# A fused transformer block on one core: layer normalisation cut into tiles between the score steps, GpSimd's bias additions held back, drains inside its store loop, and weight copies in other places

### What does this kernel compute?

```python
x = x + xcond(layernorm(x), ctx, ctx, tau, delta, Wq, bq, Wk, bk, Wv, bv, Wo, bo)
x = x + ffn(layernorm(x), router_w, router_b, w1, b1, w2, b2)
# xcond: scores = (q k^T) * tau + delta; softmax(scale * scores) v; then Wo, bo
# ffn:   top1 = argmax(softmax(x router_w + router_b)); for its expert only:
#        a, g = split(x w1[e] + b1[e]);  y = (a * sigmoid(g)) w2[e] + b2[e]
```

### What does the change do?

The edits in four groups.

1. **Table of steps.** The normalisation of chunk 2 leaves the stretch ahead of the table and is done one tile per step at (-1, 2) to (-1, 5). The statistics of chunk 3 go from (0, 4) to one tile per step at (-1, 16) to (-1, 19), its normalisation from (0, 6) to one tile per step at (0, 5) to (0, 8). The projections of q start later (`Q_AT`) and their parts stand at other distances. The first turn of maxima is one step later in each chunk.
2. **POOL's order of starting.** Its work on V and K waits until chunk 2 is normalised, its 16 bias additions until chunk 3 is.
3. **Drains.** POOL gets three `drain` instructions: ahead of the store loop, and in it after the stores of items 8 and 14.
4. **Weight copies of the first quarter.** ACT copies the weights of item 1 ahead of `copy_in(0)` and `copy_in(1)`; inside the loop it does `copy_in` and `gates` ahead of its two `move_piece`; DVE's `move_piece` stands three items ahead of the mixed item and no longer two.

```diff
-MAX_AT = ((-1, 20), (0, 1))
+MAX_AT = ((-1, 21), (0, 1))
...
-STATS1_AT = {3: (0, 4)}
-NORM1_AT = {3: (0, 6)}
+STATS1_AT = {3: (-1, 16)}
+NORM1_AT = {2: (-1, 2), 3: (0, 5)}
...
-Q_AT = {1: (-1, 2), 2: (-1, 11), 3: (0, 9)}
-TURN_X, PROJECT_0, PROJECT_1, LESS_HIGH_0, LESS_HIGH_1, LESS_MID_0, LESS_MID_1 = 0, 2, 4, 5, 6, 8, 9
+Q_AT = {1: (-1, 4), 2: (-1, 16), 3: (0, 11)}
+TURN_X, PROJECT_0, PROJECT_1, LESS_HIGH_0, LESS_HIGH_1, LESS_MID_0, LESS_MID_1 = 0, 2, 5, 5, 8, 8, 9
...
+RETIRED_AT = (8, 14)
...
             def add_bo(t):
-                pool.wait_ge(ln1_done, t // TPC + 1)
                 if t == 0:
+                    pool.wait_ge(ln1_done, CHUNKS)
                     pool.wait_ge(s_bo, 16)
...
             power1(2)
 
+            pool.wait_ge(ln1_done, CHUNKS - 1)
             pool.wait_ge(s_v_inputs, 32)
...
-                for chunk in ln_due(c, i, STATS1_AT):
+                for chunk in ln_due(c, i - TPC + 1, STATS1_AT):
                     power1(chunk)
...
             load_b1(QUARTERS - 1, 0)
+            pool.drain()
             for j in range(ITEMS):
...
+                if j in RETIRED_AT:
+                    pool.drain()
             pool.wait_ge(s_out, 16 * SLOT_TILES)
...
             move_w1(0, 0, 0, 0)
+            load_expert(1)
+            move_w1(1, 1, 1, 0)
             copy_in(0)
             copy_in(1)
-            load_expert(1)
-            move_w1(1, 1, 1, 0)
...
+                for n in range(tiles_upto(j + 1), tiles_upto(j + 2)):
+                    copy_in(n)
+                gates(j, j)
                 for ahead, at in ((3, 2), (2, 3)):
                     for task in piece_due(0, j, ahead):
                         load_expert(piece_number(task, at))
                         move_piece(0, task, at, 0)
-                for n in range(tiles_upto(j + 1), tiles_upto(j + 2)):
-                    copy_in(n)
-                gates(j, j)
...
+            def norm1_tile(c, n):
+                if n == 0:
+                    dve.wait_ge(rstd1_done, c + 1)
+                    if c >= 2:
+                        dve.wait_ge(xt_ready, KD * (c - 1))
+                t = TPC * c + n
+                ins = dve.tensor_scalar(xn[:, c % 2, n, :], x_sb[:, t, :], mv1[:, t, 0:1], rstd1[:, t:t + 1],
+                                        ALU.subtract, ALU.mult)
+                if n == TPC - 1:
+                    ins.then_inc(ln1_done, 1)
...
-            norm1(2)
...
-                for chunk in ln_due(c, i, STATS1_AT):
-                    stats1_of(chunk)
-                for chunk in ln_due(c, i, NORM1_AT):
-                    norm1(chunk)
+                for n in range(TPC):
+                    for chunk in ln_due(c, i - n, STATS1_AT):
+                        stats1_tile(chunk, n)
+                        if n == TPC - 1:
+                            means1(chunk)
+                    for chunk in ln_due(c, i - n, NORM1_AT):
+                        norm1_tile(chunk, n)
...
-                for task in piece_due(0, j, 2):
+                for task in piece_due(0, j, 3):
                     load_expert(piece_number(task, 1))
```

More of the change, by code:

```diff
@@ L1525, in split3, with stats1_tile, means1 @@
                 dve.tensor_tensor(low, rest, mid, ALU.subtract).then_inc(signal, 1)
[L1527 to L1530, removed]
+            def stats1_tile(c, n):
+                if n == 0:
+                    dve.wait_ge(s_x[c], 16)
+                step(dve.bn_stats(stats1[:, TPC * c + n, :], x_sb[:, TPC * c + n, :]))
+            def means1(c):
                 settle()
@@ L1534, in stats1_of @@
                 ins.then_inc(ln1_stats, 1)
-            def norm1(c):
[L1537 to L1544, removed]
+            def norm1_tile(c, n):
+                if n == 0:
+                    dve.wait_ge(rstd1_done, c + 1)
[6 more added lines that the diff above has]
+                    ins.then_inc(ln1_done, 1)
+            def stats1_of(c):
+                for n in range(TPC):
+                    stats1_tile(c, n)
+                means1(c)
+            def norm1(c):
+                for n in range(TPC):
+                    norm1_tile(c, n)
             def rest_of_first_q(m):
```

### Where does the old version spend its time?

How to read it: one execution, slowest core, us unless ns; L and a number is a source line. 1 busy time by engine, 2 the same in 40 slices (tenths; PEclk the granted TensorE clock), 3 DMA queues, 4 the chain that set the end, 5 groups by cost and what they waited for, 6 DMA issues and landing times.

```text
span 419.9 us, 8483 instructions
## 1 busy us (share of the span) xinstructions
PE 387.9 (92%) x2828; PEld 279.0 (66%) x2828; DVE 264.7 (63%) x664; ACT 226.9 (54%) x360; POOL 120.1 (29%) x164
## 2 busy tenths in 40 slices
PE   5969789999999899887999999999999999999991
PEld 2745444466565455756977878879788897978870
DVE  4696966777876653873666656566565666656661
ACT  3225547656565466305857656556565564655640
POOL 4082092011010260428887500000000000143432
PEclk9869859999999899969999999999999999999996
DMA  6685494081011465307887505910049000011211
GB/s 219 141 217 111 84 207 171 6 176 69 13 51 54 174 277 170 132 13 227 302 256 235 174 27 189 413 40 12 27 171 420 38 21 25 12 65 47 75 50 38
DMA packets 26165, 54.05 MB, mean 129 GB/s; under 512 B 6726, under 2 KB 16778, under 8 KB 25994
## 3 DMA queue, kind: packets, MB, share of 16 engines
q1 hardware_dynamic: 20954, 41.48, 30.8%
q0 software_dynamic: 3664, 11.19, 8.2%
q10 hardware_dynamic: 1516, 0.99, 1.0%
HBM read 39.20 MB, written 7.01 MB: 110 GB/s over the span
## 4 chain that ended last, share of the span: by engine, by line
PE 77%; DVE 8%; ACT 4%; issue 3%; DMA 2%; ACTq 1%; POOL 1%; SPq 1%; DVEq 0%; POOLq 0%
PE bank L1208 26%; PE bank L1253 12%; PE bank L1232 5%; PE bank L992 4%; PE bank L931 3%; PE bank L1073 3%; PE bank L1260 3%; PE bank L894 3%; PE bank L970 3%; PE bank L982 3%; DVE row_max L1603 2%; PE bank L1048 2%; PE bank L1100 1%; DMA delta_sb<-in_delta_dram 1%; PE bank L870 1%
## 5 line engine op out<-in xcount | busy, mean ns | idle before, releaser
L1208 PEld LDWEIGHTS bank<-slot_io,w_now 128*128 128x128 f32 x1024 | 122.4, 192 | 8.2 <-issue 5.5
L1208 PE MATMUL bank<-slot_io,w_now 128*128 128x128 f32 x1024 | 126.2, 276 | 1.3 <-ACT w_now L1440 0.8
L1872 DVE TENSOR_TENSOR hidden<-bank,b_sb 128x512 f32<-128x512 f32 x64 | 44.2, 691 | 56.3 <-PE bank L1208 56.1
L1440 ACT ACTIVATE w_now<-w_sb 128x1024 f32 x66 | 68.9, 1046 | 10.5 <-issue 10.2
L1453 ACT ACTIVATE gate<-hidden 128x256 f32<-128x256 f32 x76 | 31.6, 415 | 72.4 <-DVE hidden L1872 59.8
L1253 PE MATMUL bank<-w_sb,act_ut 128*128 x256 | 66.9, 384 | 0.0
L1603 DVE TENSOR_REDUCE row_max<-bank 128x3 f32<-128x462 f32 (+1 forms) x96 | 52.9, 579 | 15.4 <-PE bank L931 15.2
L1360 ACT ACTIVATE probs<-bank 128x512 f32<-128x512 f32 x80 | 45.6, 597 | 24.4 <-PE bank L970 14.5
L1253 PEld LDWEIGHTS bank<-w_sb,act_ut 128*128 128x128 f32 x256 | 43.7, 191 | 11.6 <-issue 8.3
L821 POOL DMA_INDIRECT b_lane<-q_parts,lane_row x12 | 11.5, 959 | 111.4 <-DVE hidden L1876 110.2
L699 POOL TENSOR_SCALAR var<-mv 128x1 f32<-128x1 f32 (+2 forms) x18 | 4.2, 233 | 125.2 <-DVE mv L1640 89.6
(11 more groups left out here) (188 smaller groups left out, 534.5 us busy)
## 6 DMA issues: line engine op xcount, KB each, us to landing
w_sb<-in_weights_dram SPq DMA_DIRECT2D x32, 768.0 KB, 6.6
q_stack<-q_split SPq DMA_DIRECT2D x18, 256.0 KB, 5.0
rows<-row_buf SPq DMA_DIRECT2D x17, 256.0 KB, 2.1
x_sb<-in_x_dram SPq DMA_DIRECT2D x4, 512.0 KB, 5.3
b_sb<-in_b_dram SPq DMA_DIRECT2D x1, 1024.0 KB, 7.2
k_stack<-k_split SPq DMA_DIRECT2D x12, 77.0 KB
q_stack<-q_split ACTq DMA_DIRECT2D x6, 128.0 KB, 3.2
q_stack<-q_split SPq DMA_DIRECT2D x6, 128.0 KB, 3.9
```

The source lines that it names most:

```text
L1208: ins = pe.matmul(h_ps[ring(j)][:, P * m:P * (m + 1)], w1_now[:, ring(j), k, P * m:P * (m + 1)], slot_io[:, tile, P * k:P * (k + 1)], star ...
L1440: act.activation(w1_now[:, ring(j), :, :].rearrange("p k n -> p (k n)"), w_sb[:, bass.ds(buffer + experts[number], 1), 0:KD * 2 * HQ].rear ...
L1872: dve.tensor_tensor(hidden[:, ring(j), :, :], h_ps[ring(j)][:, :].rearrange("p (m n) -> p m n", n=P), b1_now.to_broadcast([P, HIDDEN_BLOCK ...
```

### What were the times without the change?

| | us |
|---|---|
| runs, median (lowest, highest) | 420.94 (418.73, 421.57) |
| the profiled execution's own time | 421.68 |
| its span, first to last instruction | 419.9 |
| mean granted TensorE clock | 0.952 |
| busy PE, DVE, ACT, POOL | 387.9, 264.7, 226.9, 120.1 |

### Did it help?

The kernel now needs 2.4% less time.

The changed kernel takes 409.28 us (408.36 to 411.61, four runs) against 420.0 of the kernel before in the same group of runs: ratio 0.9755, 95% interval 0.9727 to 0.9783. Forecast was 408.5. Its profiled execution took 411.61 with a span of 409.8, against 421.68 and 419.9: 10.1 us less, where the sum had said 12.4.

A forecast was written before the change was run, and what follows sets the result against it. PE bounds the looped quarters at full clock; slack lay in attention up to 78 us, the experts' first quarter and the end. 6.3 + 1.9 + 4.2 = 12.4 us off the median 420.94 gives 408.5, range 405.5 to 415.

The forecast's parts named there:

- the first two terms: Steps of attention up to 47 us, 0.4 us less, and steps (0, 0) to (0, 11), 7.6 us less.
- the last two: First quarter of the experts, 1.9 us less, and the end of the program, 4.2 us less.
- Up to 47 us: Table of steps up to 47: last maxima at 47.0, not 47.4, so 0.4 us less, between 0 and 2.9.
- the failed step: POOL starts some 6.3 us later; its products are first asked for near 46, so under about 8 us late costs nothing.
- the walk: Adding up step durations up to 47 us: DVE's first maxima come 2.9 us sooner, its last only 0.4 us sooner.
- Steps (0, 0) to (0, 11): Main term: if the clock stays up, DVE sets the pace; 9.4 for 17.0 us, 7.6 less; at half speed 2.2.
- rival (a): The clock falls at the same place anyway, over part or all of twelve steps: costs 1.7 to 5.4 us; chance 0.20.
- Steps (0, 12) to (0, 23): Bound by PE, these steps also get the moved projection of 1.72 us: 1.7 us more.
- First quarter: Experts' first quarter: PE's waits for ACT's and DVE's weight copies, 0.8 and 1.1, both go: 1.9 us less, bounds 0.8 to 2.3.
- The end: POOL's closing drain costs 0.08 us per transfer since the last drain; with earlier drains 4.2 us less, bounds -4.3 and +1.3.
- (b): Drain cost isn't by transfer; inner drains are fixed costs or do nothing: 4.2 to 5.5 us missing, 412.7 to 414; chance 0.15.
- (d): Drains wait in the store loop; over 1% slower from 10.3 us per drain, about 425; chance 0.04.

### Why the prediction came out as it did

**Total.** Right in direction and size; the profiled execution missed the sum by 2.3 us, 3.0 lost in the first two terms and 0.6 gained in the last two. That the median came as close as 0.8 (409.28 for 408.5) is in part luck: the other runs had a clock of 0.975 to 0.983, the profiled one 0.971, and the forecast stood on 420.94 where the kernel before had 420.0 in the group of the result. The gain itself was 10.7 for 12.4, and 8.1 when measured again.

**Up to 47 us: the failed step.** "The price is nothing while it is less than about 8 us late" was wrong. POOL's V was 5.8 us later (31.08 for 25.28), within the 8 given. The split of c = -1 was even done 3.1 us earlier than before (43.49 for 46.61), so the whole 2.9 of the earlier start was kept up to there, where the walk had kept 0.4. But what POOL issues last is a transfer, and I counted its instruction and not its way: 7.67 us from issue to landing. Its successor, the score of (0, 0), was moved earlier by the same change, so the cover of 8 us shrank from both ends. The measured term is 0.3 us more for 0.4 less. What it cost in the end is less sure: PE waits 3.0 to 3.7 us, the traces give back 0.1 to 1.6 of it when the wait is gone, and the 3.4 of the medians has the later falls of the clock in it.

**Steps (0, 0) to (0, 11): right mechanism, clock wrong.** At full clock, which only the empty matmuls gave, the stretch takes 9.8 to 10.2 us, forecast 9.4. I held it for likelier that the clock stays up, since PE's work ahead of 48.6 counted 2.9 of 3.4 us. The wait for the ones took that away, and even without this wait it fell; rival (a) happened, with 2.6 (12.0 for 9.4) of its 1.7 to 5.4 us. The tiles of chunk 3 were 0.40 each and POOL's bias additions started at 56.44 behind them, as said. The maxima of (0, 23) were done at 74.8 and not near 72; with the ones early at 72.9.

**Steps (0, 12) to (0, 23).** +1.7 forecast, +1.6 measured, the same in every kernel with the new table (15.0 to 15.2 us).

**Holding POOL back.** The sum took the tiles at 0.34 as a gain. The tiles were short (0.32 from their start to the next instruction's), but in executions with a low clock (0.77 and 0.76 over the stretch) it is not shorter, 10.01 against 9.75, since DVE was not the bound; at full clock it was 8.12. The rule of the Trainium skill ("SBUF — State Buffer", section "SBUF: two separate sides", an exclusive lock between the two engines) fits three of the four tiles beside POOL, 0.71 to 0.92 us for 0.40; one took 0.44.

**First quarter.** 1.9 forecast, 2.3 in the trace and 2.0 with the copies alone; both waits gone, nothing late in their place.

**The end.** 4.2 forecast, 4.4 measured, and the cost by transfer hit at a point that had not been seen (1.77 for 1.85). Wrong were the inner drains: 0.9 and 0.7 forecast, 3.0 and 3.1 measured, and 5.0 for 3.3 (by the recorded rule, with the 36 transfers ahead of it, 3.1). They seem to contain the wait for the transfer just issued (2.4 us to landing for a store in the median), which I allowed only as an aside; no run tries that apart. It cost nothing, as the aside said: the store behind is late, the last is not. Rivals (b) and (d) fell. The sentence of the Trainium skill in "VectorE: DVE Perf Modes", section "The DRAIN you can't avoid" (some 12 ns on all engines) would have given no gain here; POOL's 375, 1768 and 4729 ns contradict it.

### What carries over to other kernels?

When an engine is held back, follow its last product to its landing, transfers under load included, and set that against the consumer's new time, not the old one. An engine made faster in a stretch gains only where it ends the waits: take the hold away once and look at the stretch, before keeping it. And where an engine ends with many software-issued transfers, put its drain where it idles.

The best kernels of this study are the changed one without the hold of V and K (407.93) or with the ones issued ahead of it (407.66, and 407.90 with two empty matmuls besides); the runs do not tell the three apart.

### What did the runs show of the hardware?

- POOL's closing drain after its transfers have landed: 0.17 us after none, 0.38 after 4, 1.77 after 21, 4.73 after 57.
- PE's clock: empty matmuls in place of idle time kept the granted clock at 1.00 (2.4 GHz) where it fell to 0.50 (1.2 GHz) without. From 130 to 190 us kernels that do the same work had a mean of 0.97, 0.91 or 0.89, and the time from the split after (0, 23) to the last store went with it: 329.1 to 329.5, 331.5 to 332.0, and 333.3 to 333.4.
- A transfer of 48 KB took 7.67 us from issue to landing beside transfers of 256 KB; the two of its kind took 3.8 in the median when they were issued at 33.18 in the kernel before.
- VectorE's normalisation of a 128x256 tile took 0.40 us with GpSimd idle and 0.71, 0.44, 0.86 and 0.92 beside it.
